# A decoder layer on one core: the transposed k is copied by VectorE, FFN weights and gate tiles get waits of their own, and the order tables are new

### Which function is being tuned?

```
x = x + attn(layernorm(x))          # 16 heads of 16, RoPE on q and k, causal softmax, @ Wo
x = x + xattn(layernorm(x), ctx)    # softmax(x @ ctx.T / 16 where mask) @ ctx, 0 where no key is valid
x = x + ffn(layernorm(x))           # 8 experts of 176, top 2 of a softmax gate, plus a shared one of 352
```

### What was edited?

Five things are changed:

1. The two k groups of each block (`tr.4n+2`, `tr.4n+3`) are copied from PSUM by DVE, in a new step `kt`. `st_ok` becomes two semaphores, `qt_ok` (ACT) and `kt_ok` (DVE).
2. A piece of w1 or w2 is now a pair of hidden tiles for both halves of the channels (2 x 256 elements), and pieces go in the order in which `up` needs them. `up` of the first token group waits for its own pair in `w1_ok` and `w2_ok`, where `up.0` used to wait for all 14 pieces.
3. `cb_in` becomes 11 semaphores, one for each gate tile, and the 18 DMAs of a group are issued tile by tile.
4. `valid` is applied by ACT in the copy of `pt`; DVE's multiplication (L673) goes.
5. All five rows of `ORDER` are new.

Of the table of orders, one line of each kind:

```diff
     "SP": """
-        ln1.0 mt.0 mt.1 mt.2 ro.0 w3.0 ct.0 mt.3 ro.1 ct.1 cb.0 ct.2 ct.3 cb.1 y.0 y.1
+        ln1.0 mt.0 mt.1 mt.2 ro.0 w3.0 ct.0 mt.3 ro.1 ct.1 cb.0 ct.2 y.0 ct.3 cb.1 y.1
...
     "PE": """
-        xt.0 qk.0 v.0 qk.1 early.11 tr.0 tr.1 xt.1 early.1 tr.2 early.2 tr.3 qk.2 m.0 m.1 tr.4 tr.5 qk.3 tr.6
+        xt.0 qk.0 v.0 qk.1 early.10 xt.1 tr.0 tr.1 qk.2 tr.2 tr.3 v.1 tr.4 tr.5 m.0 m.1 tr.6 m.2 tr.7 m.3 qk.3
...
```

The code:

```diff
         def up_weights(i):
+            piece = (i + UPW - 2) % UPW
             parts = ((w1_raw, w1_hi, w1_lo), (w2_raw, w2_hi, w2_lo))[i // UPW]
-            return [v[:].rearrange("p k n -> p (k n)")[:, i % UPW * 512:(i % UPW + 1) * 512] for v in parts]
+            return [v[:, :, 2 * P * piece:2 * P * (piece + 1)] for v in parts]
...
             def load_comb(g):
                 sp.wait_ge(s["ct_out"], 16 * (GT // S) * (g + 1))
...
+                for j in range(FE):
+                    if g:
+                        sp.wait_ge(s["hc_ok"], j + FT - FE + 1)
+                    for p0, n, e in rows_of(j):
                         sp.dma_start(comb_b[p0:p0 + n, j, :],
                                      comb_dram[e:e + 1, g * GT:(g + 1) * GT].broadcast_to([n, GT]))\
-                            .then_inc(s["cb_in"], 16)
+                            .then_inc(s[f"cb_in{j}"], 16)
...
                 elif part == "tr":
...
-                    if c < 2:
-                        act.copy(q_t[0:SLOT, n // NT % 2, pairs, 0, tok], st[0:SLOT])
-                        act.copy(q_t[SLOT:SHIFT, n // NT % 2, pairs, 1, tok], st[SLOT:SHIFT]).then_inc(s["st_ok"], 1)
-                    else:
-                        act.copy(k_t[:, n // NT % 2, pairs, tok], st).then_inc(s["st_ok"], 1)
+                    act.copy(q_t[0:SLOT, n // NT % 2, pairs, 0, tok], st[0:SLOT])
+                    act.copy(q_t[SLOT:SHIFT, n // NT % 2, pairs, 1, tok], st[SLOT:SHIFT]).then_inc(s["qt_ok"], 1)
...
                 elif part == "pt":
                     act.wait_ge(s["xpt_ps"], b + 1)
-                    act.copy(tail_t[:], halves_of(ps_tail)).then_inc(s["xph_ok"], 1)
+                    act.wait_ge(s["valid_ok"], 1)
+                    act.activation(tail_t[:], halves_of(ps_tail), ACT.Identity, scale=valid[:, b:b + 1])\
+                        .then_inc(s["xph_ok"], 1)
...
+                elif part == "kt":
+                    n, c = divmod(b, 4)
+                    if n // NT >= 2 and n % NT == 0:
+                        dve.wait_ge(s["s_ps"], 3 * NG * (n // NT - 1))
+                    dve.wait_ge(s["st_ps"], b + 1)
+                    tok = slice(n % NT * P, (n % NT + 1) * P)
+                    dve.tensor_copy(k_t[:, n // NT % 2, 4 * (c - 2):4 * (c - 2) + 4, tok],
+                                    ps_st[c % 2][:].rearrange("p (j q) -> p j q", j=4)).then_inc(s["kt_ok"], 1)
...
                 elif part == "xc":
                     dve.wait_ge(s["xp_ok"], NT * (b + 1))
-                    link(dve.reciprocal(xs_rec[:, :, 0], xs_sum[:]))
-                    dve.wait_ge(s["valid_ok"], 1)
-                    link(dve.tensor_scalar(xs_coef[:, :, 0], xs_rec[:, :, 0], valid[:, b:b + 1], None, ALU.mult))
+                    link(dve.reciprocal(xs_rec[:], xs_sum[:]))
...
-                        dve.wait_ge(s["cb_in"], 16 * CB * (g + 1))
+                        dve.wait_ge(s[f"cb_in{j}"], 16 * len(rows_of(j)) * (g + 1))
...
-                    if b >= 2:
-                        pe.wait_ge(s["st_ok"], b - 1)
+                    if c >= 2:
+                        pe.wait_ge(s["qt_ok"], 2 * n + c - 1)
+                    elif n:
+                        pe.wait_ge(s["kt_ok"], 2 * (n - 1) + c + 1)
...
                     g, n = divmod(m, FT)
+                    if g == 0 and n < FT - 1:
+                        pe.wait_ge(s["w1_ok"], (n + 1) // 2 + 1)
+                        pe.wait_ge(s["w2_ok"], (n + 1) // 2 + 1)
                     if m == 0:
-                        pe.wait_ge(s["w12_ok"], 2 * UPW)
```

More of the change, by code:

```diff
@@ new lines @@
+        early.2 m.18 pv.0 m.19 m.20 s.8 s.9 m.21 pv.1 m.22 m.23 s.10 s.11 early.3 mt.1 tr.16 tr.17 early.3 pv.2
+        tr.18 s.12 s.13 tr.19 tr.20 s.14 tr.21 s.15 tr.22 s.16 pv.3 tr.23 early.5 s.17 s.18 ot.0 s.19 m.24 m.25
+        pv.4 wo.0 s.20 m.26 m.27 s.21 s.22 pv.5 m.28 s.23 m.29 m.30 xt.3 m.31 t2.0 m.32 m.33 xs.0 m.34 m.35 qk.6
+        pt.0 mt.2 pv.6 ro.0 qk.7 tr.24 tr.25 s.24 s.25 pv.7 tr.26 v.3 tr.27 s.26 late.1 t3.0 tr.28 tr.29 s.27
+        lg.0 tr.30 tr.31 s.28 s.29 m.36 m.37 s.30 s.31 ct.0 late.1 m.38 m.39 ot.1 s.32 m.40 m.41 wo.1 m.42 m.43
@@ new lines @@
+        s.33 s.34 pv.8 s.35 late.1 m.44 m.45 m.46 m.47 t2.1 mt.3 xs.1 pv.9 s.36 s.37 pv.10 late.2 pt.1 s.38 ro.1
+        s.39 s.40 pv.11 s.41 s.42 late.1 s.43 late.6 s.44 s.45 late.1 s.46 late.2 t3.1 late.3 pv.12 lg.1 s.47
+        pv.13 late.1 up.0 ct.1 pv.14 ot.2 up.1 wo.2 pv.15 up.2 dn.0 dn.1 t2.2 up.3 xs.2 up.4 pt.2 up.5 ro.2 dn.2
+        dn.3 up.6 t3.2 up.7 lg.2 dn.4 dn.5 up.8 ct.2 dn.6 ot.3 dn.7 wo.3 up.9 up.10 t2.3 up.11 xs.3 up.12 pt.3
+        dn.8 dn.9 ro.3 dn.10 up.13 dn.11 t3.3 dn.12 dn.13 lg.3 up.14 up.15 ct.3 up.16 dn.14 dn.15 up.17 dn.16
@@ L224, in decoder_layer @@
         names += ["xn_lo_ok2"]
+        names += [f"cb_in{j}" for j in range(FE)]
         s = {n: sem(n) for n in names}
@@ L229, in up_weights, with rows_of @@
         def up_weights(i):
+            piece = (i + UPW - 2) % UPW
             parts = ((w1_raw, w1_hi, w1_lo), (w2_raw, w2_hi, w2_lo))[i // UPW]
-            return [v[:].rearrange("p k n -> p (k n)")[:, i % UPW * 512:(i % UPW + 1) * 512] for v in parts]
+            return [v[:, :, 2 * P * piece:2 * P * (piece + 1)] for v in parts]
         def halves(a_hi, a_lo, b_hi, b_lo):
             return ((a_hi, b_hi), (a_hi, b_lo), (a_lo, b_hi))
-        UPW = FT * P * KC // 512
-        CB = sum(1 for e in range(E) for r in range(e * I, (e + 1) * I) if r == e * I or r % P == 0)
+        UPW = FT // 2
+        def rows_of(j):
+            cuts = sorted({j * P, (j + 1) * P} | {e * I for e in range(E) if j * P < e * I < (j + 1) * P})
+            return [(r - j * P, q - r, r // I) for r, q in zip(cuts, cuts[1:])]
         def steps(engine):
@@ L452, in _ @@
                     raw, hi, lo = up_weights(b)
-                    act.copy(hi, raw).then_inc(s["w12_hi_ok"], 1)
+                    act.copy(hi, raw).then_inc(s["w1_hi_ok" if b < UPW else "w2_hi_ok"], 1)
                 elif part == "w3":
@@ L917, in _ @@
                     if b == 0:
-                        pe.wait_ge(s["st_ok"], 4)
+                        pe.wait_ge(s["qt_ok"], 2)
+                        pe.wait_ge(s["kt_ok"], 2)
                         pe.wait_ge(s["const"], 2)
```

104 lines of the change are left out of this document (44 added, 60 removed).

### What does the profiler show before the change?

One profiled execution on the slowest core, in us unless ns is written; L12 is line 12 of the kernel. 1 busy time (PEld: TensorE's weight loads), 2 busy tenths in 40 slices (PEclk: granted clock), 3 DMA queues, 4 the chain that ended last, 5 costly groups with the idle time before them and its releaser, 6 DMA issues.

```text
span 287.1 us, 4943 instructions
## 1 busy us (share of the span) xinstructions
PE 270.9 (94%) x1841; PEld 214.1 (75%) x1841; DVE 159.7 (56%) x349; ACT 179.8 (63%) x304; POOL 119.7 (42%) x133
## 2 busy tenths in 40 slices
PE   8869989999999989999899999999999999899994
PEld 2446756777687667776678888998899897799884
DVE  5563571583488627776454276846474541843553
ACT  8387728899997599999676864444726420422230
POOL 5389931597287644999773922001020000000000
PEclk9988999999999999999989999999999999999999
DMA  7990000000000207002002920000000099000002
GB/s 231 343 388 12 1 5 0 2 0 5 0 2 2 75 1 242 17 6 73 2 1 72 265 68 2 0 3 1 0 0 2 1 223 254 1 0 2 0 2 73
DMA packets 11879, 17.08 MB, mean 60 GB/s; under 512 B 1904, under 2 KB 8272, under 8 KB 11856
## 3 DMA queue, kind: packets, MB, share of 16 engines
q1 hardware_dynamic: 11856, 16.78, 19.0%
HBM read 15.63 MB, written 1.08 MB: 58 GB/s over the span
## 4 chain that ended last, share of the span: by engine, by line
PE 69%; POOL 9%; DMA 6%; ACT 5%; SPq 4%; DVE 3%; issue 2%; DVEq 0%; ACTq 0%; POOLq 0%
PE bank L754 25%; PE bank L767 11%; PE bank L862 11%; PE bank L913 4%; POOL prob_lo L394 3%; DMA gate_raw<-gate 3%; PE bank L808 3%; SPq L270 3%; PE bank L761 3%; PE bank L787 2%; PE bank L794 2%; PE bank L832 2%; DMA comb_b<-comb_dram 2%; POOL w_lo L400 2%; PE bank L812 2%
## 5 line engine op out<-in xcount | busy, mean ns | idle before, releaser
L394 POOL TENSOR_TENSOR prob_lo<-prob,prob_hi 128x1536 f16<-128x1536 f32 x16 | 49.7, 3116 | 18.3 <-ACT prob_hi L516 18.3
L754 PE MATMUL bank<-x_hi,w_hi 128*128 128x512 f32 x112 | 45.9, 410 | 1.0 <-DVE h_c L722 0.9
L551 ACT CAST h_hi<-h_c 128x512 fp32r<-128x512 f32 x28 | 17.4, 620 | 44.0 <-PE bank L862 23.6
L754 PE MATMUL bank<-x_hi,w_lo 128*128 128x512 f32 x112 | 44.2, 395 | 0.0
L754 PE MATMUL bank<-x_lo,w_hi 128*128 128x512 f32 x112 | 44.1, 393 | 0.0
L585 DVE TENSOR_REDUCE negm<-bank 128x2 f32<-128x512 f32 (+1 forms) x48 | 31.5, 686 | 10.0 <-PE bank L789 6.5
L722 DVE TENSOR_TENSOR h_c<-bank,h_s 128x512 f32<-128x512 f32 x28 | 19.3, 689 | 28.4 <-PE bank L754 18.2
L862 PE MATMUL bank<-w_hi,h_hi 128*128 128x256 f32 x112 | 32.5, 290 | 0.3 <-DVE h_lo L736 0.3
L862 PE MATMUL bank<-w_lo,h_hi 128*128 128x256 f32 x112 | 31.7, 283 | 0.0
L862 PE MATMUL bank<-w_hi,h_lo 128*128 128x256 f32 x112 | 31.7, 283 | 0.0
L736 DVE TENSOR_TENSOR h_lo<-h_c,h_hi 128x512 fp32r<-128x512 f32 x28 | 19.7, 705 | 16.7 <-ACT h_hi L551 16.6
(11 more groups left out here) (128 smaller groups left out, 605.0 us busy)
## 6 DMA issues: line engine op xcount, KB each, us to landing
w_raw<-w SPq DMA_DIRECT2D x3, 1792.0 KB, 9.1
comb_b<-comb_dram SPq DMA_DIRECT2D x8, 256.0 KB, 4.3
res<-x SPq DMA_DIRECT2D x4, 256.0 KB, 7.2
ctxt_s<-ctx_t SPq DMA_DIRECT2D x4, 256.0 KB, 5.6
ctx_s<-ctx SPq DMA_DIRECT2D x4, 256.0 KB, 5.6
out<-res SPq DMA_DIRECT2D x8, 128.0 KB, 3.1
comb_b<-comb_dram SPq DMA_DIRECT2D x4, 224.0 KB, 4.6
wqkv_s<-wqkv SPq DMA_DIRECT2D x1, 768.0 KB, 5.3
```

The costliest lines, as they stand in the source:

```text
L394: eng.tensor_tensor(prob_lo[:, b % 2], prob[:, b % 2], prob_hi[:, b % 2], ALU.subtract)\
L551: act.copy(h_hi[:, m % 2], h_c[:, m % 2]).then_inc(s["hhi_ok"], 1)
L754: ins = pe.matmul(dst, a(k), c(k), start=(k == 0 and i == 0), stop=(k == kt - 1 and i == 2))
```

### How long did it take before?

| | before |
|---|---|
| median of 3 executions | 286.81 us (286.28 to 290.19) |
| the profiled execution | 288.7 us, of which its span is 287.1 us |
| PE busy | 270.9 us (94%), 1841 matmuls |
| ACT busy | 179.8 us (63%) |
| DVE busy | 159.7 us (56%) |
| POOL busy | 119.7 us (42%) |
| chain that ended last | PE 69%, POOL 9%, DMA 6%, ACT 5% |

### Faster or slower?

The kernel now needs 1.0% less time.

The changed kernel takes **284.1 us** (median of 4 runs, 283.5 to 284.3); the kernel before had 287.0 in the same comparison (4 runs, 286.3 to 290.2). The ratio is 0.990, 95% interval 0.987 to 0.993; in a second comparison, `a_again`, 6 runs beside 23 of before, it was 0.989 (0.985 to 0.994). It is a small gain, under the 2% that I had set as the bound. I had predicted 284.9 us, range 281.5 to 288.0.

The account below looks back on a forecast made before the run. PE was nearly always busy, its 7.6 us of idle time capping the gain at 6.7 us. Terms +0.4 - 1.15 - 0.2 - 0.9 = -1.9 us off the median 286.8 gave 284.9 us, 80% range 281.5 to 288.0.

Parts of the forecast that it names:

- the difference is not from any step that I price: Baseline: the profiled execution was 1.9 us above the median of three, so the sum was taken off the median, 286.8.
- More: Rival, chance 0.14: both half-clock spells go and ACT, not POOL, paces the third stretch; 281 to 282.5 us.
- Up to mt.1: Start to `mt.1`: `mt.0` about 3.3 us later, six copies off ACT give 2.9 back; +0.4 us, ends -1.5 and +2.
- mt.1 to qk.7: PE paces: moved work -1.4, four more idle products +0.85, half of PE's idle time -0.6; -1.15 us.
- qk.7 to h.8: Until ACT reaches `h.8`: k copies and one `w_hi` go, s.24 and s.25 come in; -1.4 us, ends -2.5 and 0.
- h.8 to h.13: POOL has seven pieces of w_lo in place of five before `h.13`: +2.3 us, sure if POOL sets the pace.
- h.13 to up.0: s.47 comes ahead of `pv.13`, and ACT's work there sums to 3.2 us against 4.3 before: -1.1, ends -1.3 and 0.
- FFN: After `up.0`: gate tiles of their own end PE's 0.93 us standstill, -0.9 us; looser `up.0` wait, `y.0` and `valid` 0.
- DVE's copies: The 16 k copies take 0.69 us each, ends 0.58 and 0.8; 11 us of DVE, which has room.
- the rival of copies caught behind POOL: Rival, chance 0.03: DVE's k copies are held behind POOL, up to 3 us each; 295 us if four were on the path.
- Slower: Rival, chance 0.12: POOL's two extra pieces land where it has no gap, `h.8` no earlier; 2 to 3 us more, up to 290.
- my three signs of being wrong: PE waits over 1 us in one place for `k_t`, POOL waits for ACT between `h.9` and `h.13`, or clock spells move.

Follow-up runs that it names:

- a_again: The changed kernel as it is, run once more (6 runs) beside 23 runs of the kernel before: ratio 0.989 (0.985 to 0.994).
- a_cold: The changed kernel without the 10 idle products behind `qk.1`, so PE waits in one piece ahead of `xt.1`: 284.8 us.
- b_fill: The kernel before with 17 idle products in place of 11 behind `qk.1`, nothing else moved: 287.0 us, ratio 1.001 (0.998 to 1.004).
- a_kact: The changed kernel with the 16 k copies back on ACT, all other rows as changed: 288.5 us at full clock, ratio 1.008.
- a_lean: The changed kernel without 14 of its 42 idle PE products: 283.9 us at full clock, 284.0 over all runs.
- v_late: The changed kernel with w12.10 to w12.13 moved behind `h.15` on POOL and behind `up.0` to `dn.1` on ACT: 284.9 us at full clock.
- v_mt3: The changed kernel with `pv.9` ahead of `xs.1` on PE and DVE, ACT's `mt.3` copy ahead of `vm.3`, `w12.13` behind `h.11`: 283.7 us at full clock.
- b_gate: The kernel before with only a semaphore for each gate tile and its pieces loaded tile by tile: 285.0 us at full clock, ratio 0.997.
- a_valid: The changed kernel with the product with `valid` back on DVE and ACT's copy plain again: 283.5 us.

### Why was the prediction right, and where not?

The time lay 0.8 us from my number, and all terms together came to -2.1 us where I had -1.9. But three of the terms rest on a wrong reason, and the baseline had an error of its own.

- **The baseline.** I took the sum off the median of before, 286.8, as if the spells were the same before and after. Two thirds of before's runs carry one or more, 1.6 us in the medians; the changed kernel's mostly don't. The step "the difference is not from any step that I price" left them without a term, though the change takes 1.2 us off by them: 287.4 to 283.9 in the medians of all runs, 2.3 at full clock. Why it meets fewer is not shown. `a_cold` shows that the changed kernel needs the products ahead of `xt.1` for it (0.9 us in the medians), but before had eleven of them in the same place, and filling the rest of its wait in `b_fill` changed nothing. My rival *More* had the spells go, but tied that to ACT taking over the pace.
- **Up to mt.1: +0.4 predicted, -2.5 measured** (+1.6 and -4.1). Two steps failed. For `mt.0` I added up the products moved ahead of it (5.6 us) and took off only PE's visible waits. But before, the maxima there go at DVE's pace, eight in 5.53 us, and PE's products for them are spread out without showing as idle. Before's order without a spell, at the starts of three pairs of products, and the changed kernel, at two:

```profile
34.43 0.51 PE L795 MATMUL bank<-k_t,q_t 112*128 112x256 f32 x2
35.24 0.50 PE L795 MATMUL bank<-k_t,q_t 112*128 112x256 f32 x2 [0.18 <-DVE negm L586]
35.85 0.50 PE L795 MATMUL bank<-k_t,q_t 112*128 112x256 f32 x2
```

```profile
34.39 0.59 PE L798 MATMUL bank<-k_t,q_t 112*128 112x256 f32 x2
34.85 0.48 PE L798 MATMUL bank<-k_t,q_t 112*128 112x256 f32 x2
```

  0.6 to 0.8 us from one to the next there, 0.46 here: the products of `v.2`, `qk.4` and `qk.5` slid into that slack; this is read from the spacing, no run isolates it. For the piece behind, I priced only the six copies that leave ACT (-2.9) and not that the 5.6 us of products leave it too. `a_kact` shows how much is the order's: the piece is 3.2 us shorter from it, and 0.9 more from the copies. Whether it is PE's products or ACT's work that the order took out is not shown: ACT too has 2.45 us less there (19.23 against 21.68), and by `a_lean` PE's idle products there were worth nothing.
- **mt.1 to qk.7: -1.15 predicted, -0.3 measured.** Work that left (1.4) less idle products that came (0.85) is -0.55; the -0.6 that I took off PE's waits didn't come (PE is idle for 1.3 us of the piece, in `b_fill` for 1.15). That half was a guess. `a_lean` shows that most of an idle product comes back as a wait: five fewer there, 1.1 us, made the piece 0.3 us shorter.
- **qk.7 to h.8: -1.4 predicted, -1.3 measured.** Counting what ACT has ahead of `h.8` was right. POOL's rows for `h.8` with `h.9`, and for `h.13` (before: the earlier trace rows):

```profile
106.16 6.18 POOL L392 TENSOR_TENSOR prob_lo<-prob,prob_hi 128x1536 f16<-128x1536 f32 x2 [6.26 <-ACT prob_hi L512]
134.20 3.10 POOL L392 TENSOR_TENSOR prob_lo<-prob,prob_hi 128x1536 f16<-128x1536 f32 x1
```

- **h.8 to h.13: +2.3 predicted, +2.8 measured, for the wrong reason.** I called it sure, as POOL had two more pieces of w_lo and no gaps. `v_late` took four pieces away and the stretch did not shorten. POOL's work filled waits. What sets the length instead is not shown in full; the waits at `h.11` point at the chain between PE's `pv`, ACT's `h` and POOL's subtraction, in PE's order, and `v_mt3`, which moves one `pv`, made the stretch 0.4 us shorter (30.7). That the number came near is luck as far as the runs show. One difference is that PE is busy for 28.0 us in it, in before without a spell for 26.6: `h.8` starts at an earlier point of PE's row, so that `m.37` and `ct.0` now fall behind it, with two idle products more. How much of the 2.8 us that carries is open.
- **h.13 to up.0: -1.1 predicted, -0.2 measured** against before without a spell. s.47 ahead of `pv.13` saved less than ACT's sum of 3.2 us promised (it took 3.85).
- **FFN: -0.9 predicted, -0.9 measured.** No other wait stood behind the one removed, so the gain came in `b_gate` by itself. There the same piece is even 1.6 us shorter than in `b_fill` (140.9 against 142.4), so 0.7 of it does not show in the changed kernel; why is open. The price of 0 for `valid` held in `a_valid`; `y.0` and the paired weight pieces were not run alone.
- **DVE's copies.** I took 0.69 us from the nearest row. All 16 of them (ns: least, median, most):

```profile
L636 DVE CAST k_t<-bank x16: 678/686/692, 23.0 to 104.7; 128x512 fp32r<-128x512 f32 x16
```

  None of them takes longer, also beside POOL's subtractions (those at 27.44 and 29.57 us lie beside w_lo), so the rival of copies caught behind POOL (0.03) is out. The Trainium skill, "SBUF — State Buffer" (§ Who interferes with whom), has it so for an instruction with at most one SBUF input outside the two-port modes, and the trace agrees: 692 ns at most. The product with `valid` was held: 1.98 us in `a_valid` and 2.48 in before, against 0.23 with POOL idle. The Trainium skill, "VectorE: DVE Perf Modes" (§ Specifications), has ScalarE closer to PSUM. The trace agrees as far as ACT's copy is 0.1 us shorter, and PE's weight loads waited 0.8 us in all for DVE's copies; it speaks against the change by little.

The sum came out right because errors met, and that is luck: in the first stretch I had 1.7 and 1.2 us too much, in the later ones 0.85, 0.5 and 0.9 too little. The rival *Slower* was also added up wrongly: with my term of -1.15 kept it is 1.2 us above before, not 2 to 3.

Of the signs that I named, the times were off by 2 to 4 us: `mt.0` at 40.5 (43.5), `mt.1` at 60.6 (64.5), `qk.7`'s end at 94.1 (97.2), `h.8` on POOL 5.3 us earlier than before (2), `up.0` at 141.2 (143.3). Those of the FFN (138.0 us to PE's last product, I had 137.7) and of DVE's copies came. And two of my three signs of being wrong came: the clock spells went, and POOL waited for ACT between `h.9` and `h.13`, at `h.12`:

```profile
129.43 3.12 POOL L392 TENSOR_TENSOR prob_lo<-prob,prob_hi 128x1536 f16<-128x1536 f32 x1 [0.56 <-ACT prob_hi L512]
```

### What carries over to other kernels?

Before you price an engine as the pace of a stretch, ask what its fill is: take the filler away in thought (or in a run), and see whether anybody waits less. A row without gaps, PE's with idle products or POOL's with pieces of weights, is no proof that the engine sets the pace. And a baseline has a distribution of its own: read the clock of every run before a difference of 1% is put down to a change.

### What did the runs show of the hardware?

- A wait of PE of 3.50 us was followed at once by about 3.5 us at the granted clock 0.50 (`a_cold`, 18.0 to 21.5 us); with 1.31 us of wait behind 2.3 us of products it stayed at 1.00 (the changed kernel). Runs of before with one or more spells take 1.6 us more in the median than those without.
- Spells also come behind shorter waits: in `v_late` at 120.6 us, behind two of 0.47 and 0.46 us, and in `b_gate` at 104.9 us, behind one of 1.35 us. The same waits were there without a spell in another execution: 0.48 and 0.46 us in the changed kernel at 118.9 and 120.3 us, 1.35 us in `b_fill`. So one profile with a spell, or without, proves nothing about the wait ahead of it.
- A DVE multiplication of two elements (for each partition) from SBUF took 1.98 and 2.48 us beside POOL's subtraction and 0.23 with POOL idle; a copy of 512 elements from PSUM took 0.68 to 0.69 all 16 times.
- The trace left out ten matmul records of one kernel, the same number in two executions, all of idle products.
